# Causal mask of an attention's row maxima: added by VectorE in its reduction, or by TensorE as a matmul into the bank

**Profile.** One profiled execution on the slowest core, in us unless ns is written; L12 is line 12 of the kernel. 1 busy time (PEld: TensorE's weight loads), 2 busy tenths in 40 slices (PEclk: granted clock), 3 DMA queues, 4 the chain that ended last, 5 costly groups with the idle time before them and its releaser, 6 DMA issues. The chain is left out here.

```text
span 1169.0 us, 24388 instructions
## 1 busy us (share of the span) xinstructions
PE 1077.7 (92%) x8338; PEld 570.0 (49%) x8338; DVE 893.5 (76%) x2579; ACT 772.9 (66%) x1543; POOL 266.5 (23%) x795
## 2 busy tenths in 40 slices
PE   8999999999999989999988998888889798899997
PEld 6465665555766655566655532221112221237775
DVE  5999889872434498999978999899999889903435
ACT  4476776766444447777676667888888688874443
POOL 4234333231003023433324221021110110100001
PEclk8899999999999999999999999999999999999999
DMA  7256431100001601333222211002111000000000
GB/s 199 62 121 154 111 82 41 35 31 1 1 1 38 156 21 43 101 99 97 71 71 49 56 34 29 18 17 37 32 37 38 11 17 11 7 1 1 10 10 19
DMA packets 39562, 57.61 MB, mean 49 GB/s; under 512 B 9408, under 2 KB 14992, under 8 KB 39056
## 3 DMA queue, kind: packets, MB, share of 16 engines
q1 hardware_dynamic: 39440, 56.06, 19.5%
HBM read 30.81 MB, written 24.64 MB: 47 GB/s over the span
## 5 line engine op out<-in xcount | busy, mean ns | idle before, releaser
L906 ACT ACTIVATE probs<-bank 128x512 f32<-128x512 f32 x1088 | 576.4, 602 | 211.9 <-PE bank L1353 210.8
L1024 DVE TENSOR_REDUCE tile_max<-bank 128x1 f32<-128x512 f32 x768 | 494.9, 683 | 49.9 <-PE bank L1339 48.0
L1339 PE MATMUL bank<-qk 125*128 125x512 bf16 (+1 forms) x1280 | 385.9, 354 | 56.8 <-DVE tile_max L1024 41.8
L1353 PE MATMUL bank<-qk 128*128 128x128 bf16 (+1 forms) x1664 | 383.2, 308 | 5.9 <-ACT probs L906 5.5
L1382 PE MATMUL bank<-probs,v_head 128*32 128x512 f32 (+3 forms) x3328 | 303.4, 453 | 0.1
L1339 PEld LDWEIGHTS bank<-qk 125*128 125x128 bf16 (+1 forms) x1280 | 105.4, 96 | 334.8 <-DVE tile_max L1024 227.6
L1020 DVE CUSTOM_DVE_ANT_0 bank<-bank,future 128x512 f32<-128x512 f32 (+3 forms) x512 | 243.4, 506 | 15.9 <-PE bank L1339 15.9
L1193 DVE SCALAR_TENSOR_TENSOR acc<-bank,gate,acc 128x128 f32<-128x128 f32 x248 | 69.7, 344 | 148.1 <-PE bank L1508 148.1
L1353 PEld LDWEIGHTS bank<-qk 128*128 128x128 bf16 (+1 forms) x1664 | 137.8, 96 | 67.2 <-ACT probs L906 22.0
L1382 PEld LDWEIGHTS bank<-probs,v_head 128*32 128x32 f32 x3328 | 139.7, 109 | 53.0 <-issue 30.1
L926 ACT ACTIVATE probs<-bank,sb_b 128x512 f32<-128x512 f32 x128 | 80.9, 683 | 120.2 <-PE bank L1496 120.1
(11 more groups left out here) (144 smaller groups left out, 637.3 us busy)
## 6 DMA issues: line engine op xcount, KB each, us to landing
qk<-qk_parts SPq DMA_DIRECT2D x160, 144.0 KB
qk_parts<-q_parts SPq DMA_DIRECT2D x48, 192.0 KB, 2.4
qk_parts<-k_parts SPq DMA_DIRECT2D x48, 192.0 KB, 2.9
qk_parts<-q_parts SPq DMA_DIRECT2D x24, 96.0 KB, 2.3
qk_parts<-k_parts SPq DMA_DIRECT2D x24, 96.0 KB, 2.9
sb_w<-in_w SPq DMA_DIRECT2D x8, 256.0 KB, 3.8
sb_w<-in_w SPq DMA_DIRECT2D x2, 1024.0 KB, 5.4
qk<-neg_rows SPq DMA_DIRECT2D x96, 6.0 KB
```

The lines of the kernel that those rows point to most:

```text
L906: nc.scalar.activation(probs[:, hd.probs_place(c), :], S2[i % len(S2)][:], ACT.Exp, scale=hd.a.scale).then_inc(sem("probs"), 1)
L1024: ins = nc.vector.tensor_reduce(largest, s1[:, at:at + P * count], AX.X, ALU.max)
L1339: ins = mm(s1[:, at:at + P * count], qk[hd.query_rows, hd.place, 0, P * t:P * (t + 1)], qk[hd.query_rows, hd.place, 1, P * k0:P * (k0 + co ...
L1353: ins = mm(s2[:, at:at + P * count], qk[hd.key_rows, hd.place, 1, P * j:P * (j + 1)], qk[hd.key_rows, hd.place, 0, P * q0:P * (q0 + count) ...
```

**Old kernel.**

| | before |
|---|---|
| time, median of 3 runs (lowest to highest) | 1169.98 us (1169.11 to 1170.76) |
| the profiled execution: its own time, its span | 1170.76 us, 1169.0 us |
| mean granted TensorE clock | 0.989 |
| TensorE busy | 1077.7 us (92%) |
| VectorE busy | 893.5 us (76%) |
| ScalarE busy | 772.9 us (66%) |
| GpSimd busy | 266.5 us (23%) |
| masked reductions (L1020), first and last start | 27.4 us, 660.2 us |
| masked reductions with the read of their result (L1020) | 243.4 us + 71.9 us, 512 of each |
| plain reductions from a bank (L1024) | 494.9 us, 768 |
| matmuls of `scores_by_query` (L1339) | 385.9 us busy, 1280 |

**Task.**

```python
def _L0_attn_ref(x, Wq, bq, Wk, bk, Wv, bv, Wo, bo):
    ...
    attn = scale * jnp.einsum('bhqd,bhkd->bhqk', q, k)
    causal = jnp.tril(jnp.ones((s, s), dtype=bool))
    attn = jnp.where(causal[None, None], attn, -jnp.inf)
    attn = jax.nn.softmax(attn, axis=-1)
    ans = jnp.einsum('bhqk,bhkd->bhqd', attn, v)
    ans = ans.transpose(0, 2, 1, 3).reshape(b, s, d)
    return ans @ Wo.T + bo
...
    x = _layernorm(x + _L0_attn_ref(x, ...))
    x = _layernorm(x + _L0_ffn_ref(x, ...))    # top-2 of 8 experts
    x = _layernorm(x + _L1_attn_ref(x, ...))   # causal, low-rank q and k
    x = _layernorm(x + _L1_ffn_ref(x, ...))    # attention without a mask, then experts
```

**Patch.** For the causal attentions the four blocks on the diagonal of a half of the query tiles now form a chunk of their own (chunks 0 and 1 of nine). TensorE first multiplies the bf16 identity by `mask16`, four copies of a bf16 tile with -3e38 above the diagonal, into the whole bank, and the four score blocks accumulate on it. VectorE reduces such a chunk in one plain instruction with four results per partition. The other seven chunks hold blocks below the diagonal, and their reductions are plain ones. `tile_max` keeps three partial maxima of a query tile instead of two.

```diff
--- before.py
+++ after.py
@@ -55,9 +55,11 @@
         self.causal = causal
         if causal:
 
-            self.by_query = [
-                [(3, 0, 4)], [(7, 0, 4)], [(7, 4, 4)], [(6, 0, 4)], [(6, 4, 3), (0, 0, 1)],
-                [(5, 0, 4)], [(5, 4, 2), (1, 0, 2)], [(4, 0, 4)], [(4, 4, 1), (2, 0, 3)]]
+            diagonal = [[(i, i, 1) for i in range(4 * c, 4 * c + 4)] for c in range(2)]
+            self.by_query = diagonal + [
+                [(7, 0, 4)], [(7, 4, 3), (1, 0, 1)], [(6, 0, 4)], [(6, 4, 2), (2, 0, 2)],
+                [(5, 0, 4)], [(5, 4, 1), (3, 0, 3)], [(4, 0, 4)]]
+            self.maxima = 3
 
             self.by_key = [
                 [(i, i, 1, 3) for i in range(4)], [(0, 4, 4, 0)], [(1, 4, 4, 1)], [(2, 4, 4, 2)],
@@ -73,6 +75,7 @@
             self.adds = 3
         else:
             self.by_query = [[(i, 4 * c, 4)] for i in range(TB) for c in range(2)]
+            self.maxima = 2
             self.by_key = [[(j, 4 * half, 4, 2 * half + j % 2)] for two in range(0, TB, 2) for half in range(2)
                            for j in range(two, two + 2)]
             self.masked = ()
@@ -81,9 +84,8 @@
             self.adds = 1
         self.chunks = len(self.by_key)
 
-    def ends_at_diagonal(self, t, first, count):
-
-        return self.causal and first + count - 1 == t
+    def query_diagonal(self, c):
+        return self.causal and c < 2
 
 
 ATTENTIONS = [Attention(0, 8, 8, True), Attention(1, 8, 8, True), Attention(2, 4, 4, False)]
@@ -365,7 +367,7 @@
         by_quarter = sb("by_quarter", [P, 2, 4, 4, 27])
         pairs = sb("pairs", [P, 4, 27])
         total = sb("total", [P, 2, TB, 27])
-        tile_max = sb("tile_max", [P, RING, TB, 2])
+        tile_max = sb("tile_max", [P, RING, TB, 3])
         neg_max = sb("neg_max", [P, RING, TB])
         neg_rest = sb("neg_rest", [P, 2, TB])
         neg_parts = sb("neg_parts", [P, RING, PARTS, TB], BF16)
@@ -391,7 +393,7 @@
         iota = sb("iota", [P, E])
         ident = sb("ident", [P, P])
         ident16 = sb("ident16", [P, P], BF16)
-        future = sb("future", [P, 4 * P])
+        mask16 = sb("mask16", [P, 4, P], BF16)
         w_sb = {n: sb("sb_" + n, list(ap.shape)) for n, (ap, _) in inp.items()
                 if n not in ("x", "q_aT", "k_aT", "k_b")}
 
@@ -627,13 +629,13 @@
             nc.gpsimd.affine_select(out=ident[:], in_=ident[:], compare_op=ALU.not_equal, fill=1.0, base=0,
                                     pattern=[[-1, P]], channel_multiplier=1).then_inc(sem("identity"), 1)
             constant(nc.gpsimd.memset(ident16[:], 0.0))
-            constant(nc.gpsimd.memset(future[:], 0.0))
+            constant(nc.gpsimd.memset(mask16[:], 0.0))
             pool.wait_ge(sem("constants"), made[0])
             constant(nc.gpsimd.affine_select(out=ident16[:], in_=ident16[:], compare_op=ALU.not_equal, fill=1.0, base=0,
                                              pattern=[[-1, P]], channel_multiplier=1))
 
-            constant(nc.gpsimd.affine_select(out=future[:, 3 * P:4 * P], in_=future[:, 3 * P:4 * P], compare_op=ALU.is_ge,
-                                             fill=LOWEST, base=0, pattern=[[-1, P]], channel_multiplier=1))
+            constant(nc.gpsimd.affine_select(out=mask16[:], in_=mask16[:], compare_op=ALU.is_ge, fill=LOWEST, base=0,
+                                             pattern=[[0, 4], [-1, P]], channel_multiplier=1))
             constant(nc.gpsimd.memset(tile_max[:], LOWEST))
             constant(nc.gpsimd.memset(minus_half[:], -0.5))
             constant(nc.gpsimd.memset(qk[:, :, 0, :], 0.0))
@@ -1012,22 +1014,21 @@
                 dve.wait_ge(sem("scores_q"), i + 1)
                 if c == 0:
                     ge(dve, "neg_max", g - RING + 1)
-                at = 0
-                for t, first, count in a.by_query[c]:
-                    largest = tile_max[:, hd.slot, t, first // 4:first // 4 + 1]
-                    if a.ends_at_diagonal(t, first, count):
-
-                        ins = nc.vector.tensor_tensor_reduce(
-                            out=s1[:, at:at + P * count], in0=s1[:, at:at + P * count], in1=future[:, P * (4 - count):4 * P],
-                            scale=1.0, scalar=LOWEST, op0=ALU.add, op1=ALU.max, accum_out=largest)
-                    else:
-                        ins = nc.vector.tensor_reduce(largest, s1[:, at:at + P * count], AX.X, ALU.max)
-                    at += P * count
+                if a.query_diagonal(c):
+                    ins = nc.vector.tensor_reduce(tile_max[:, hd.slot, 4 * c:4 * c + 4, 0],
+                                                  s1[:].rearrange("p (t k) -> p t k", k=P), AX.X, ALU.max)
+                else:
+                    at = 0
+                    for t, first, count in a.by_query[c]:
+                        which = (1 if a.causal else 0) + first // 4
+                        ins = nc.vector.tensor_reduce(tile_max[:, hd.slot, t, which:which + 1],
+                                                      s1[:, at:at + P * count], AX.X, ALU.max)
+                        at += P * count
                 ins.then_inc(sem("max_taken"), 1)
                 if c == a.chunks - 1:
                     dve.wait_ge(sem("max_taken"), CHUNKS[g + 1])
                     ge(dve, "neg_parts", 4 * (g - RING + 1))
-                    nc.vector.tensor_reduce(neg_max[:, hd.slot, :], tile_max[:, hd.slot], AX.X, ALU.max,
+                    nc.vector.tensor_reduce(neg_max[:, hd.slot, :], tile_max[:, hd.slot, :, 0:a.maxima], AX.X, ALU.max,
                                             negate=True).then_inc(sem("neg_max"), 1)
 
             def normalise(i):
@@ -1334,10 +1335,16 @@
                 if c == 0:
                     pe.wait_ge(sem(f"qk_in{hd.slot}"), qk_loaded(hd))
                 ge(pe, "max_taken", i + 1 - len(S1))
+                first = True
+                if a.query_diagonal(c):
+                    mm(s1[:], ident16[:], mask16[:].rearrange("p t k -> p (t k)"), start=True, stop=False,
+                       skip_group_check=True)
+                    first = False
                 at = 0
                 for t, k0, count in a.by_query[c]:
                     ins = mm(s1[:, at:at + P * count], qk[hd.query_rows, hd.place, 0, P * t:P * (t + 1)],
-                             qk[hd.query_rows, hd.place, 1, P * k0:P * (k0 + count)], start=True, stop=True)
+                             qk[hd.query_rows, hd.place, 1, P * k0:P * (k0 + count)], start=first, stop=True,
+                             skip_group_check=not first)
                     at += P * count
                 ins.then_inc(sem("scores_q"), 1)
```

**Predicted.** The prediction took TensorE to bound the causal stretches, busy 59.0 of 60 us. Mask matmuls add 28 us, 9 us are absorbed, leaving 19 us: 1170 + 19 = 1189 us, range 1176 to 1201 us.

**Outcome.** Run time went up by 1.3%.

The changed kernel is slower: 1184.53 us median (1183.36 to 1187.97, 4 runs) against 1170.37 us (1169.11 to 1171.65, 4 runs) for the kernel before, beside it on the same chips. The ratio is 1.0127, with a 95% interval of 1.0105 to 1.0148, so some 15 us.

What follows compares the result with a forecast made beforehand.

Steps and rivals of the forecast that it cites:

- this mechanism and this direction: Causal stretches: two more matmuls per head land on TensorE, the fullest engine; 19 us slower, chance of slower 0.87.
- The size of the added work: TensorE, 64 causal heads: two more matmuls of 512 columns each, 0.44 us a head, 28 us in all.
- The weight loads: Eight small diagonal matmuls per causal head: their additional weight loads are hidden, or cost a few us at most.
- The idle time of TensorE: Causal stretches: 1.0 us idle in 60, about 0.1 us per head, more in later parts, absorbs some added work.
- VectorE's gain: Causal reductions: masked and plain both hold VectorE 0.60 us; only about 0.1 us of read latency per chunk goes.
- the shorter latency at a chunk's end: Read behind a chunk's last instruction goes: about 0.1 us before TensorE regains the bank, mattering only where TensorE waits.
- 9 us absorbed in all: Causal stretches: TensorE's idle time and shorter waits for VectorE take 9 of the 28 us added.
- The strongest counter-case: Causal heads: VectorE's masked reductions pace TensorE; up to 51 us back against 28 added, near 1150 us; chance of faster 0.08.

**Why the forecast was right, and which of its terms were off.**

**The main cause: TensorE had no room for the mask matmuls.** The change gives each of 64 causal heads two more matmuls of 512 columns. Added alone to the kernel before, they made it 21 us slower (ratio 1.0177, interval 1.0151 to 1.0203); taken alone out of the changed kernel, they made it 21 us faster. The changed kernel is 15 us slower, because its plain reductions give about 6 us back. The two parts add up in the traces: over 24 causal heads at full clock (the fifth to the twenty-eighth) the added matmuls alone cost 8.87 us, plain reductions alone gave back 3.56 us, and the changed kernel was 5.31 us slower. The forecast named this mechanism and this direction, and its 1189 us stands beside a measured 1184.53 us.

**The size of the added work was right.** The forecast took 0.22 us per matmul of 512 bf16 columns, from start to start, and 28 us for 128 of them. In the changed kernel the mask took 0.21 to 0.23 us from start to start, and 128 further ones, in the same places, cost 26 us, 0.20 us each. The Trainium skill, in "TensorE: Matmul & The Clock Gate", section "Wait — 56ns, not 53.3ns?", gives 215.7 ns from start to start for such a matmul on the faster clock level; the traces here agree, with 0.22 us.

**The weight loads were rightly taken as hidden.** In the changed kernel eight small matmuls with eight weight loads, one group of four behind the other, took 0.45 us, no more than two matmuls of 512 columns.

**The idle time of TensorE was sized about right in total, but the row read for it was not a good measure.** With VectorE's reductions left as they were, 7 of the 28 us did not show, with 3 us to either side by the interval of the run. Some 5 us of this are idle time, by the 3.5 us absorbed over 48 heads at full clock; the rest may be a higher clock in the first 65 us (0.90 before and 1.00 with the added matmuls, between the first head's maxima and the fifth's), which the forecast did not consider and no run settles. The forecast read 1.0 us of idle time in 60 us. By that alone, about 0.1 us a head, the whole of a program of 64 heads would absorb some 6 us, and the forecast guessed at more in later parts. But the engine's busy time hides gaps: a matmul of 512 columns is shown as 0.38 us long while the next one can start 0.22 us after it. A gap of up to 0.16 us thus leaves no idle time in the row. Some of the kernel's waiting therefore stands under busy. The Trainium skill, in "Perfetto Trace Analysis", section "Tensor Engine Instruction (MATMUL, LD_WEIGHTS)", says that the end of a TensorE instruction is estimated by a model and not measured; the rows here fit that, with 0.38 us shown for matmuls whose successors start 0.22 us after them.

**VectorE's gain was the term that was too small.** The forecast said that a masked and a plain reduction hold VectorE equally long, from two rows of full banks with 0.60 us each, and counted the shorter latency at a chunk's end only within 9 us absorbed in all. Measured, 7 us are absorbed without VectorE and the plain reductions give back 6 to 8.5 us: the kernel before with nothing changed but plain reductions took 0.9927 of its time (0.9905 to 0.9949), 8.5 us less. So about 13 us of the 28 did not show, where 9 had been forecast. The start-to-start reading itself holds for full banks followed by another reduction. It leaves out two things. One is the end of a chunk: there the read of the accumulator has to finish before the bank goes back to TensorE, and before the head's final maximum, which came 0.69 us after the start of a masked piece of 384 columns and 0.59 us after a plain one. The other is a masked piece right behind another masked one: one of 384 columns took 0.52 us to its read there, and 0.47 us behind a plain piece. A head has three such pairs. With only the last pieces of the chunks plain the kernel took 0.9935 of its time, with only the other pieces plain 0.9971. The ends of chunks are the greater part: over 24 causal heads at full clock the last pieces alone gave 3.26 us, the others alone 1.54 us, both together 3.56 us. How much of the gain each of the two effects makes is not shown.

**The strongest counter-case fell.** It held that VectorE's reductions pace TensorE, with up to 51 us to gain and a time near 1150 us. The plain reductions gave 8.5 us at the most. After the change VectorE was busy for 8.7 us less in 24 causal heads, and spent 29.0 us waiting for scores where it had waited for 16.6 us.

**The new grouping of blocks had no effect that shows.** With the mask matmuls removed, the regrouped kernel took 0.9947 of the time before (0.9932 to 0.9962), the old grouping with plain reductions 0.9927 (0.9905 to 0.9949). Over 24 causal heads at full clock the two took 179.51 and 179.54 us. A cost or gain of 2 us over the whole kernel is not ruled out by the intervals.

**Not settled:** in the profiled executions the kernels with plain reductions but no mask matmuls had their first head's maxima 2.3 to 3.3 us earlier (31.8 to 32.8 us against 35.1 us), with a mean granted clock of 0.78 to 1.00 between 20 and 30 us against 0.66 before. The changed kernel, with plain reductions as well, stood at 34.7 us. In the kernel before the granted clock was 0.54 from 20 to 22 us already, and its first reduction of scores began at 27.4 us; in these others that reduction began at 24.5 to 25.3 us. So this lead was there before a plain reduction could give any. Part of the 6 to 8.5 us may come from this start and not from the heads; over all their runs the mean clocks of these kernels (0.987 to 0.989) were no higher than that of the kernel before (0.989).

**What to carry to other kernels.**

Moving a mask from VectorE into a matmul did not pay here, where TensorE had little room: each masked bank of 512 columns cost TensorE 0.22 us, and the simpler reductions gave back less than that. Before trading work between two engines that both look busy, take the added cost from start-to-start intervals and ask which engine waits for which; here VectorE had 16.6 us of waits for TensorE in 24 heads before the change. For an instruction in two parts, look at who waits for the second part, and at how long the next instruction takes beside it, not only at how soon the next one starts. And compare the granted clock of the stretches before putting a difference of a few us down to the change.

**What the hardware showed beyond that.**

At 750 us the granted clock of TensorE dropped in the profiled execution of the changed kernel, far from the change, in a place where it did not drop before. Busy times by stretch, with the clock behind them:

```profile
748.00:750.00 2.00, 0.62 (x3) 0.10 (x2) 2.00 (x4) 2.00 (x7) 0.00 (x0) 1.00 0.00 0
750.00:752.00 2.00, 1.94 (x13) 0.72 (x13) 0.30 (x1) 1.76 (x5) 0.16 (x1) 0.68 0.45 67
752.00:754.00 2.00, 2.00 (x13) 0.17 (x5) 0.36 (x1) 0.33 (x1) 0.38 (x1) 0.50 0.51 117
```

The same work of the kernel before, in its own execution:

```profile
733.00:735.00 2.00, 0.69 (x5) 0.10 (x3) 2.00 (x4) 2.00 (x7) 0.00 (x0) 1.00 0.00 0
735.00:737.00 2.00, 1.87 (x13) 0.67 (x13) 0.37 (x1) 1.83 (x5) 0.09 (x1) 1.00 0.42 63
```

In both TensorE had been busy for a third of the two microseconds before. One fell to 0.50, the lower of the two levels (1.2 GHz), and the step from head 69 to head 70 took 13.60 us; the other stayed at 1.00, and the step took 12.07 us. The eight kernels profiled fall into two groups here: this step took 13.5 to 13.7 us in five of them and 12.1 us in three, among which is the kernel before with plain reductions. A difference of 1.5 us between two single traces can be this and nothing of the change.
